# A drain of GpSimd between two gathers in place of a fill of eight columns and the wait for it

## The edit

The small tile, its fill, the fill's semaphore, the wait ahead of each fill (and the add on an anchor semaphore that goes with such a wait inside the loop) and one wait at the start of each pass are gone; one drain of GpSimd stands behind each gather.

```diff
@@ build
-        between = sb("between", [P, 8])
@@ class Edges
-                self.filled = each("filled_between")
@@ pool_edges
             w = On(e, anchor)
             w.wait_ge(L.cleared.at(0))
-            if L.filled.base:
-                w.wait_ge((L.filled.sem, L.filled.base))
 ...
                         e.indirect_dma_start(rows[:, u, g, 0:L.width], None, L.src_rows,
                                              bass.IndirectOffsetOnAxis(ap=edge_sb[:, u, g:g + 1].bitcast(I32), axis=0)
                                              ).then_inc(L.gat[c].sem(it), 16)
-                        w.hold_ge(L.filled.at(it, g - 1) if g else L.filled.at(it, G - 1, lag=1))
-                        e.memset(between[:, :], 0.0).then_inc(L.filled.sem, 1)
+                        e.drain()
```

## The computation

```python
xl, xr = x @ Wl + bl, x @ Wr + br
xj = xl[src]                                   # one gathered row of 128 floats for each edge
logits = leaky_relu(xj + xr[dst], 0.2) @ att
m = segment_max(logits, dst, num_segments=n)
ex = exp(logits - m[dst])
denom = segment_sum(ex, dst, num_segments=n)
out = segment_sum((ex / (denom[dst] + EPS))[:, None] * xj, dst, num_segments=n) + bias
x = layernorm(x + out)
```

## The kernel as it stood

| | before |
|---|---|
| median of 3 | 14652.86 us |
| profiled execution: time / span of its trace | 14652.56 us / 14650.7 us |
| granted TensorE clock, mean | 0.708 |
| busy: PE, DVE, ACT, POOL | 11139.6, 8708.2, 5268.7, 10065.7 us |
| first pass, 1000 to 2500 us: PE, DVE, POOL busy | 1170.09, 954.07, 1235.87 us |
| third pass, 9000 to 11000 us: PE, DVE, POOL busy; clock | 1812.90, 743.76, 1604.89 us; 0.50 |
| fourth pass, 11500 to 14300 us: PE, DVE, POOL busy | 2190.76, 2283.41, 1846.57 us |
| fills (L609) | 6656, 104 to 209 ns, median 123 ns |
| gathers (L605) of the four passes, first to last start | 412.0 to 2653.1, 2859.3 to 5060.0, 9031.8 to 11214.5, 11768.7 to 14308.0 us |

### Profiler output for the unedited kernel

The page is one execution under the profiler, slowest core; times in us unless marked ns, Lnnn a source line. Parts: engine busy times, 40 slices in busy tenths (PEclk is TensorE's granted clock), DMA queues, the critical chain, the costliest instruction groups (busy, mean ns, idle before and its releaser), DMA issues. The chain is left out here.

```text
span 14650.7 us, 289031 instructions
## 1 busy us (share of the span) xinstructions
PE 11139.6 (76%) x62263; PEld 9237.2 (63%) x62263; DVE 8708.2 (59%) x31544; ACT 5268.7 (36%) x12943; POOL 10065.7 (69%) x15090
## 2 busy tenths in 40 slices
PE   2777777677777758888888835999998578888883
PEld 1666666567666646666666634777776556766762
DVE  5566666566666645555555444333334878888887
ACT  0454555255555413333333301443443123333330
POOL 0788888388888738888888803888885067777771
PEclk6888888788888857666666655555555777777775
DMA  2111111111111134444444432222221111111111
GB/s 59 54 53 53 53 53 53 42 54 53 53 54 53 49 100 39 39 39 39 39 39 39 38 74 56 55 54 54 54 54 47 39 53 51 50 50 51 50 50 40
DMA packets 810968, 742.31 MB, mean 51 GB/s; under 512 B 266417, under 2 KB 692930, under 8 KB 810010
## 3 DMA queue, kind: packets, MB, share of 16 engines
q0 software_dynamic: 453440, 550.05, 19.7%
q1 hardware_dynamic: 356571, 183.66, 4.8%
HBM read 541.81 MB, written 191.23 MB: 50 GB/s over the span
## 5 line engine op out<-in xcount | busy, mean ns | idle before, releaser
L640 PE MATMUL bank<-dst_side,oh_t 128*128 x9984 | 2466.8, 336 | 818.3 <-issue 599.3
L1033 POOL DMA_INDIRECT scatter_s<-dst_side x1664 | 2566.9, 1543 | 630.8 <-issue 412.5
L640 PEld LDWEIGHTS bank<-dst_side,oh_t 128*128 128x128 f32 x9984 | 1874.9, 234 | 1156.1 <-issue 1145.2
L831 DVE SCALAR_TENSOR_TENSOR agg<-agg,rescale,bank 128x130 f32 x4992 | 1680.8, 337 | 1298.7 <-PE bank L657 1064.4
L728 ACT ACTIVATE oh_e<-bank,weight,minus_w 128x128 f32<-128x128 f32 x4992 | 1876.2, 456 | 1552.3 <-PE bank L666 1487.6
L641 PE MATMUL bank<-rows,ident 128*128 128x128 f32 x9984 | 2348.3, 324 | 0.0
L605 POOL DMA_INDIRECT rows<-gather_c,edge_sb x1664 | 1644.9, 989 | 731.1 <-DMA step_sb<-step_tab 336.1
L605 POOL DMA_INDIRECT rows<-gather_a,edge_sb x1664 | 1658.9, 997 | 635.1 <-POOL between L609 300.0
L605 POOL DMA_INDIRECT rows<-gather_b,edge_sb x1664 | 1671.5, 1005 | 537.0 <-POOL between L609 308.2
L641 PEld LDWEIGHTS bank<-rows,ident 128*128 128x128 f32 x9984 | 1918.4, 239 | 0.0
L657 PE MATMUL bank<-rows,oh_e 128*128 128x130 f32 x9984 | 1888.7, 349 | 32.4 <-ACT oh_e L728 16.3
(11 more groups left out here) (267 smaller groups left out, 19481.8 us busy)
## 6 DMA issues: line engine op xcount, KB each, us to landing
rows<-gather_a,edge_sb POOLq DMA_INDIRECT x1664
rows<-gather_b,edge_sb POOLq DMA_INDIRECT x1664
scatter_s<-dst_side POOLq DMA_INDIRECT x1664, 3.3
rows<-gather_s,edge_sb POOLq DMA_INDIRECT x1664
rows<-gather_c,edge_sb POOLq DMA_INDIRECT x1664
rows<-scatter_s SPq DMA_DIRECT2D x56, 455.0 KB, 7.3
scatter_s<-rows SPq DMA_DIRECT2D x64, 390.0 KB, 5.1
edge_sb<-edge_tab SPq DMA_DIRECT2D x520, 40.0 KB
```

Of the source, the lines that this page charges most:

```text
L640: e.matmul(o, oh, dst_flat[:, bass.ds(at[g], P)], start=True, stop=False)
L831: e.scalar_tensor_tensor(old, old, rescale[:, it.slot(2, 2), g:g + 1], sum_bank(g)[:, (g % 2) * AW:(g % 2) * AW + L.aw], ALU.mult, ALU.add ...
L1033: e.indirect_dma_start(scatter_s[k], bass.IndirectOffsetOnAxis(ap=S_.target[:, it.slot(1), g:g + 1], axis=0), S_.summed[:, g % 8, :], None ...
```

## Timing with the edit

Run time went up by 89.7%.

The kernel with the drain takes 27809.64 us (median of 8, 27782.08 to 27831.48) against 14660.72 us before (8 runs, 14644.23 to 14677.31): 1.897 times as long, 95% interval 1.895 to 1.899. The whole of it lies in the four passes over the edges.

| pass | before, us | after, us | longer by |
|---|---|---|---|
| gather_a | 2241.1 | 5625.4 | 3384.3 |
| gather_b | 2200.7 | 5634.7 | 3434.0 |
| gather_s | 2182.7 | 5509.3 | 3326.6 |
| gather_c | 2539.3 | 5549.6 | 3010.3 |
| sum | 9163.8 | 22319.0 | 13155.2 |

The account below looks back on a forecast made before the run. GpSimd was taken to pace three of four edge passes at 1.25 us per gather. A gap 0.04 us shorter on 4992 gathers saves 200 us, giving 14450 us, range 14020 to 15250 (faster 0.50, within 0.2% 0.10, slower 0.40).

Parts of the forecast that it names:

- The step that failed: Between gathers on GpSimd: with a drain the gap would be about 0.27 us, 0.04 less, saving 200 us on 4992 gathers.
- The two rows that were to bound it: Profile rows for the gap between gathers: 0.18 us to start behind a fill, 0.30 us between indirect DMAs with nothing between.
- The way to the slower side: Drain keeps GpSimd's sequencer from preparing the next gather: gap 0.41 us, 0.1 us more on 4992 gathers, 15150 us; slower 0.40.
- The fill as what keeps a gather short: On GpSimd, without fills a gather takes the scatters' 1.54 us instead of 0.95; time passes 17500 us; given less weight.
- That a quicker GpSimd pays in three passes only: GpSimd paces three of four edge passes at 1.25 us per gather; gather_c is held by VectorE and TensorE.
- The fill ended nearly all idle time ahead of the gathers: In the three passes paced by GpSimd, the fill ends nearly all idle time within the gather flow, some 300 us each.
- That the fourth pass has slack: In gather_c a slower GpSimd has about 0.25 us per gather to spare: 1.53 us each against 1.25.
- The wait for tables: In the fourth pass, gather_c, the gathers were said to wait mostly for tables; no size given.

## Looking back

### Why the prediction was wrong

**What makes the kernel slower.** The drain of GpSimd waits until the gather's rows have landed, about 2.5 us behind the gather's start, and only then does the queue issue the next one. Before the change a gather kept GpSimd for 0.95 us and its rows had about 1.5 us still to go, in which at 1.25 us per gather one or two later ones were begun. The drain puts the landing, and the issue of the next gather behind it, on the path 6656 times: a gather starts every 3.27 us in place of every 1.255 us (medians). With the drain alone taken out the kernel took 14495.22 us in place of 27809.64; with an explicit wait for the landing where the drain had stood, 27905.47 us; a second drain behind the first, which finds nothing under way, took 47 ns (median) each time. In the trace nearly every drain ends 72 to 73 ns behind the landing of its gather, whether that comes after 2.4 or after 4.2 us.

**The step that failed.** The prediction had the drain let the next gather leave "when the engine is empty", and so put the gap from the end of one gather to the start of the next at about 0.27 us, 0.04 less than before. The gap is 2.31 us (median): the drain waits for the landing of the rows and not for the engine. The two rows that were to bound it, 0.18 us behind a fill and 0.30 us between two scatters, have no drain between their instructions, so they bound nothing of what a drain waits for. The wait for the landing was put at nothing without a reason. The gap has two parts. From the end of the gather on the engine to the end of the drain it is 1.6 us (median); that is the rest of the way to the landing. From the end of the drain to the next start it is 0.69 us, against 0.30 us between two gathers with nothing between them. That the issue of a gather otherwise runs in part under the gather before fits what was measured where the wait for the landing was part of the next gather itself, in the first eight turns of each pass: there the next one started 0.26 us behind the landing, and the period was 2.78 us.

That the end of a gather's record is not the end of its work could be seen in the profile of before, though not at the gathers: its page gives no landing for them, only the 0.95 us of their records, but it does for the scatters, whose records last 1.54 us:

```profile
scatter_s<-dst_side POOLq DMA_INDIRECT x1664, 3.3
```

They land 3.3 us behind their issue. And in the trace of before the fourth gather of a chunk landed 2.49 us behind its start (median of the 1413 chunks of 1664 in which no update of the semaphore is missing), with later gathers under way. The Trainium skill's page Perfetto Trace Analysis, section DMA Instruction — SWDGE (GPSIMD), states that the profiled end of such a DMA is that of the generation of descriptors, not of the movement of data. The traces agree: 0.94 us for the record, 2.5 us to the landing. The Trainium skill's page DMA: Bandwidth & Descriptors, section Anatomy of one DMA — SWDGE (gpsimd) path, fits a DMA at 2.0 us and its bytes over 436,000 per us; by that, an estimate, 64 KB take 2.15 us, and the 2.5 us measured here are somewhat more.

**The way to the slower side** (a chance of 0.40) was named with the right sign and a part of the mechanism, that the preparation of the next gather would stand in the open. That was priced at 0.1 us per gather; behind a drain it is 0.69 us to the next start, against a whole gap of 0.30 with nothing between. That the time moved to this side confirms little, as the main part of the loss, the wait for the landing, was in none of the ways named. Had that preparation been the only loss, with the drain ending 0.07 us behind the gather's record, the gap would have been 0.76 us: 0.45 more on 4992 gathers and 0.17 on the 1664 of the fourth pass, some 2500 us (an estimate from these rows). So the range, which ended at 15250 us, would have missed even without the wait for the landing.

**The fill as what keeps a gather short**, the other way named (past 17500 us), was wrong: with neither fill nor drain the gather takes 0.94 us, and the 1.54 us of a scatter are the scatter's own.

**That a quicker GpSimd pays in three passes only** held. With neither fill nor drain those three are shorter by 80, 31 and 73 us (first to last start of the gathers: 2160.9, 2169.7 and 2109.3 us against 2241.1, 2200.7 and 2182.7), and the fourth is as long as before (2539.7 against 2539.3). The fill cost less than its 0.12 us: the time to start the next gather rose from 0.18 to 0.30 us as it went. The fill ended nearly all idle time ahead of the gathers only in stretches without a pause; over the whole passes it was 300 to 308 of 428 to 635 us. **That the fourth pass has slack** held too and counted for little: it lost 3010 us where the others lost 3330 to 3430. The wait for tables, which was called most of its gathers' idle time, was 336 of 731 us, the largest share but under half.

**What is not the cause.** The granted TensorE clock is lower with the drain (0.607 in the mean against 0.708), and a matmul of the one-hots takes 439 ns against 336. TensorE was idle for 9177 us ahead of that group against 818 before, so it waits the more; in the first pass, from 1000 to 2500 us, it was busy for 673 us against 1170, at a granted clock of 0.63 against 0.86. But in the third pass the clock was 0.50 before and after (9100 to 11100 us, 16000 to 21000 us), and that pass lost 3327 us like the others; and GpSimd's gathers waited for TensorE for 240 us in all with the drain, 80 us before. VectorE's and ScalarE's busy times are unchanged (8752 and 5256 us against 8708 and 5269).

The sum, with the measured periods: in the three passes that GpSimd paces, 4992 gathers x (3.27 - 1.255) us = 10060 us, and they are longer by 10145 us. In the fourth the same product is 3350 us, and it is longer by 3010 us: there the drain took up waits that the gathers had before as well, as those for tables fell from 823 us to 518 us over the whole kernel.

### What to carry to other kernels

Before an instruction is put into a queue that issues DMAs, ask what it waits for: the engine, or the data. A gather that keeps GpSimd for 0.95 us and lands after 2.5 us is cheap only while the next one overlaps it, and anything that waits for the landing between two of them more than doubles their period. With one drain behind four gathers in place of one behind each, the kernel took 17919.35 us: 3424 us over the one without drains and not 13314, about a quarter. If a single gather must wait for a landing, a wait that is part of the gather was cheaper than a drain (2.78 us per gather against 3.25). And when every engine is mostly idle and the page says "issue", look at the queue's own instructions: here the drain's line, 6656 times 2.77 us, is the answer, and no group of busy time has it. A part of each runs beside the gather's own 0.94 us, so their durations make more (some 18400 us) than the 13314 us that they cost.

### What the runs showed of the hardware

- A drain of GpSimd with one gather under way ended 72 to 73 ns behind that gather's landing (2.4 to 4.2 us behind its start); one with four gathers issued ended 0.20 us behind the landing of the last (median); one with nothing under way took 47 ns. In the kernel with a drain behind each gather, 253 drains ended while a packet of SyncE's queue was on its way, and those too 72 to 73 ns behind the landing of their gather (5th to 95th percentile), so they did not wait for it.
- When GpSimd is held until the landing, the next gather starts 0.69 us behind the end of a drain, 0.77 us behind the landing with a semaphore's wait that is an instruction of its own (with an add on a semaphore), and 0.26 us behind it with a wait that is part of the gather; in a running stream the gap between two gathers is 0.30 us.
- A fill of 128x8 between two gathers took 0.12 us, and yet the period of the gathers was 1.255 us with it and 1.249 us without. Where the rest of the 1.1% that the kernel gains without the fill comes from was not isolated; in the first pass the step from one turn to the next took 1.80 us in the mean with the fill and 1.25 us without, which makes 57 us of the 80 by which that pass is shorter.
